# Second layer: GpSimd waits for its scatters to land, behind every four

### Which function is being tuned?

```python
def _L1_ffn_ref(x, Wr, br, ln_g, ln_b, W1, b1, W2, b2):
    ...
    xt = x.reshape(N, D)                     # N = 8192, D = 128
    logits = xt @ Wr + br                    # 8 experts
    probs = jax.nn.softmax(logits, axis=-1)
    top_p, top_idx = jax.lax.top_k(probs, TOP_K)          # 2
    weights = top_p / top_p.sum(axis=-1, keepdims=True)
    ...
    xn = (xt - mu) * jax.lax.rsqrt(var + LN_EPS)
    xe = xn[None, :, :] * ln_g[:, None, :] + ln_b[:, None, :]
    h = jax.nn.gelu(jnp.einsum('end,edh->enh', xe, W1) + b1[:, None, :], approximate=False)   # 512 hidden
    y = jnp.einsum('enh,ehd->end', h, W2) + b2[:, None, :]
    ...
    out = (weights[:, :, None] * sel).sum(axis=1)          # of the two chosen
...
x = x + _L1_ffn_ref(_layernorm(x, axis=-1), ...)
```

### What does the change do?

Where the last two batches are routed between the blocks of the second layer, the scatters are issued in groups of four, and behind each group GpSimd waits until all scatters of that batch so far have landed. Behind the output scatters of every block with an odd number GpSimd waits until these two have landed. The first layer, and the batches that are routed during the attention, are as before.

```diff
+    def pool_scatter_landed(pool, c):
+        for k in range(2):
+            for t in range(0, NT, 4):
+                pool_scatter(pool, c, k, t, t + 4)
+                pool.wait_ge(s_sc[c % RB], 256 * (c // RB) + 16 * (k * NT + t + 4))
...
@@ pool_blocks
             for r in range(TT):
                 pool.indirect_dma_start(y_d.rearrange("n k d -> (n k) d"), ...).then_inc(s_ys[i % YB], 16)
+            if last and i % 2:
+                pool.wait_ge(s_ys[i % YB], 16 * TT * (i // YB + 1))
             between(i)
...
@@ second layer, GpSimd, between
                 if i == 4:
-                    R.pool_scatter(pool, B - 2, 0)
-                    R.pool_scatter(pool, B - 2, 1)
+                    R.pool_scatter_landed(pool, B - 2)
...
                 if i == 13:
-                    R.pool_scatter(pool, B - 1, 0)
-                    R.pool_scatter(pool, B - 1, 1)
+                    R.pool_scatter_landed(pool, B - 1)
```

More of the change, by code:

```diff
@@ L423, in router @@
     R.act_normalise, R.act_copy, R.act_evacuate, R.act_logits, R.act_prefix = act_normalise, act_copy, act_evacuate, act_logits, act_prefix
-    R.row = row
+    R.row, R.pool_scatter_landed = row, pool_scatter_landed
     R.s_k, R.s_br, R.s_lgr, R.s_exd, R.s_pf = s_k, s_br, s_lgr, s_exd, s_pf
```

### What does the profiler show before the change?

The page is one execution under the profiler, slowest core; times in us unless marked ns, Lnnn a source line. Parts: engine busy times, 40 slices in busy tenths (PEclk is TensorE's granted clock), DMA queues, the critical chain, the costliest instruction groups (busy, mean ns, idle before and its releaser), DMA issues.

```text
span 1705.8 us, 33759 instructions
## 1 busy us (share of the span) xinstructions
PE 1124.7 (66%) x11463; PEld 1051.9 (62%) x11463; DVE 1164.2 (68%) x2786; ACT 1118.5 (66%) x1842; POOL 827.9 (49%) x666
## 2 busy tenths in 40 slices
PE   3787777746546664257778677767674675799970
PEld 2777677745435653146767677666673665689960
DVE  5788888856434452779999999999992724344534
ACT  5576666545435662089899999998953563678850
POOL 1114555566665564200330577677764635555550
PEclk8888888877668996568799888888975978799995
DMA  8655491144436661721221232232215544577727
GB/s 278 234 194 177 152 244 63 56 141 127 127 118 179 198 185 44 253 97 64 99 90 64 78 126 80 100 95 94 83 44 162 177 130 146 158 245 255 221 92 276
DMA packets 126268, 244.95 MB, mean 144 GB/s; under 512 B 28680, under 2 KB 77077, under 8 KB 123025
## 3 DMA queue, kind: packets, MB, share of 16 engines
q1 hardware_dynamic: 108816, 207.08, 38.9%
q0 software_dynamic: 17280, 35.70, 6.1%
HBM read 190.46 MB, written 60.37 MB: 147 GB/s over the span
## 4 chain that ended last, share of the span: by engine, by line
DVE 19%; PE 17%; issue 12%; ACT 5%; another core or an unknown queue 3%; DMA 2%; SPq 1%; POOL 0%; DVEq 0%; ACTq 0%; POOLq 0%
PE g_bp L558 6%; DVE g_late L1615 5%; ACT g_late L1847 3%; PE g_bp L1783 2%; DVE g_parts L1632 2%; DVE g_late L1626 2%; DMA g_late<-y_dram 2%; PE g_bp L548 1%; PE g_bp L550 1%; PE g_bp L549 1%; PE g_misc L538 1%; DVE g_early L1597 1%; PE g_ap L548 1%; DVE g_early L1553 1%
## 5 line engine op out<-in xcount | busy, mean ns | idle before, releaser
L1847 ACT ACTIVATE g_late<-g_late,g_steep 128x1024 fp8e4<-128x1024 f32 x400 | 420.9, 1138 | 22.0 <-issue 22.0
L194 POOL DMA_INDIRECT xs_dram<-r_row,r_pos x256 | 315.4, 1232 | 134.2 <-issue 76.3
L490 POOL DMA_INDIRECT y_dram<-g_parts,g_early x142 | 144.5, 1018 | 140.7 <-DVE g_parts L511 94.0
L490 POOL DMA_INDIRECT y_dram<-spare,early x142 | 142.3, 1002 | 107.0 <-DVE spare L511 67.0
L1033 PE MATMUL attout<-V,late 128*128 128x129 f32 x1024 | 153.0, 312 | 27.3 <-DVE late L855 27.3
L1783 PE MATMUL g_bp<-g_early,g_late 128*128 128x102 bf16 x2048 | 120.7, 230 | 74.4 <-DVE g_late L1626 74.4
L1783 PEld LDWEIGHTS g_bp<-g_early,g_late 128*128 128x128 fp8e4 x2048 | 116.7, 111 | 81.5 <-issue 81.4
L1783 PE MATMUL g_bp<-g_late 128*128 128x102 bf16 x2048 | 122.3, 231 | 65.4 <-DVE g_late L1626 64.5
L1783 PEld LDWEIGHTS g_bp<-g_late 128*128 128x128 fp8e4 x2048 | 118.1, 112 | 71.5 <-issue 71.2
L1033 PEld LDWEIGHTS attout<-V,late 128*128 128x128 f32 x1024 | 144.2, 224 | 28.3 <-DVE late L855 28.3
L182 POOL TENSOR_TENSOR r_pwo<-r_pwi,r_pwc 128x16 f32<-128x16 f32 x16 | 50.9, 3181 | 143.9 <-DVE r_pwi L239 143.8
(11 more groups left out here) (300 smaller groups left out, 3285.3 us busy)
## 6 DMA issues: line engine op xcount, KB each, us to landing
early<-in_adj SPq DMA_DIRECT2D x64, 512.0 KB, 6.7
g_late<-rows_dram SPq DMA_DIRECT2D x64, 512.0 KB
g_early<-pk_dram SPq DMA_DIRECT2D x45, 579.0 KB
early<-pk_dram SPq DMA_DIRECT2D x71, 322.0 KB
rest<-pk_dram SPq DMA_DIRECT2D x26, 579.0 KB
early<-xs_dram SPq DMA_DIRECT2D x71, 144.0 KB
g_early<-xs_dram SPq DMA_DIRECT2D x71, 144.0 KB
mask_dram<-mask SPq DMA_DIRECT2D x16, 512.0 KB
```

Source lines behind the costliest of these rows:

```text
L194: pool.indirect_dma_start(rows_d, bass.IndirectOffsetOnAxis(ap=pos[:, c % 2, k, t:t + 1], axis=0), row[:, c % RB, k, t, :], None, bounds_c ...
L490: pool.indirect_dma_start(y_d.rearrange("n k d -> (n k) d"), bass.IndirectOffsetOnAxis(ap=Xb[:, i % XB, r, D:D + 1].bitcast(U32), axis=0), ...
L1847: ins = act.activation(near[:, k % 3, j, :], s_row[:, k % 3, :], ACT.Relu, scale=STEEP, bias=steep[:, s, j, h:h + 1], saturate=False)
```

### How fast was the old version?

| | |
|---|---|
| time, median of 3 runs | 1706.1 us (1703.17 to 1708.93) |
| the profiled execution's own time | 1707.51 us |
| its span | 1705.8 us |
| TensorE busy | 1124.7 us (66%) |
| VectorE busy | 1164.2 us (68%) |
| ScalarE busy | 1118.5 us (66%) |
| GpSimd busy | 827.9 us (49%) |
| routing scatters (L194), 256 | 315.4 us |
| second layer's output scatters (L490), 142 | 144.5 us, from 1327.7 to 1657.4 |
| mean granted TensorE clock | 0.824 |

### What did the forecast say?

Long scatter runs were taken to stall the other engines, leaving 14.2 + 12.5 + 14.1 = 40.8 us of TensorE unused; with a quarter still lost, about 31 us come back. Forecast 1676 us, 8 times in 10 between 1656 and 1702.

### Faster or slower?

New time over old: 1.0131, so slower.

The kernel with the change takes 1730.29 us (median of 10 runs, 1724.11 to 1736.18), the kernel before, timed beside it, 1706.12 us. The ratio is 1.0131, with a 95% interval of 1.0105 to 1.0158: slower by 1.3%. The profiled execution after has a span of 1730.8 us.

What follows compares the result with a forecast made beforehand.

Steps and rivals of the forecast that it cites:

- GpSimd keeps up and works off its backlog: Second layer's experts: with pauses GpSimd stays within the 7.5 us of two blocks and clears about seven blocks' backlog by the end.
- Four scatters with their landing: GpSimd's cost of one group and its pause: about 3 x 1.27 + 2.1 + 0.3 = 6.2 us.
- The backlog: Output scatters waiting on GpSimd in the second layer's experts, put at about seven blocks, worked off by the end.
- The pace: Time for two blocks of the experts, 7.5 us, from 75 scatters in 140 us.
- The routing itself: Routing of a batch with pauses takes 25 us instead of 20, with slack before its blocks are loaded.
- The step that held: A long unbroken run of scatters holds up something the other engines need; a pause behind every four lets it through.
- about 31 us come back: Gain from the stalled stretches' 40.8 us of unused TensorE time, all on the path that sets the end.
- a quarter of the unused time would stay: Runs of four scatters still cost about a quarter of the 40.8 us of TensorE unused in the stalled stretches.
- the same three stretches: Windows of 20, 20 and 18 us in the scatter runs, with 14.2, 12.5 and 14.1 us of TensorE unused.
- The way to the other side: Landing under load takes 4 us, GpSimd needs 8.1 us for two blocks and limits from the last routing on: about 1714 us.
- the supply of instructions: Guess at what a long unbroken run of scatters holds up for the other engines; offered with "perhaps", no size.

### Why was the prediction wrong?

**The main cause.** The pauses behind every second block's outputs make GpSimd the limit of the experts. Issuing four scatters and waiting for their landing takes it 7.7 us for two blocks (from block 20 to block 66 it takes 177.8 us, in 23 rounds), which is more than the 7.4 us that the same blocks take where the same wait instructions stand but never pause, so the backlog of the routing is never worked off. Against those waits without pauses GpSimd was 8.2 us late when it started block 14, the first behind the second routing (1464.05 instead of 1455.83 us), and 18.9 us late at its last scatter (1681.78 instead of 1662.91 us). TensorE finished its last matmul at 1647.7 us, and GpSimd started its last scatter 34.0 us later; in the kernel before this distance was 4.5 us. With only the pauses of the routing kept, the kernel took 1706.4 us, as before; with only the pauses behind blocks, 1732.4 us. With every wait instruction in its place but none that pauses it took 1710.3 us beside 1709.7 us of the kernel before.

**The sum, in its parts.** Beside that kernel whose waits never pause (span 1708.1 us in its profile), the change (1730.8 us) ends TensorE's work 10.5 us earlier (1647.7 instead of 1658.2 us), lets GpSimd's last scatter start 34.0 instead of 4.7 us after it, which is 29.3 us, and the rest behind that takes 49.0 instead of 45.2 us, 3.8 us more: 29.3 + 3.8 - 10.5 = 22.6 us, the difference of the spans but for rounding. The 3.8 us are not put down to the change, as the kernel before had 48.4 us there. Beside the kernel before itself TensorE ends 5.2 us earlier, the distance to the last scatter is 29.6 us longer, and the rest takes 0.6 us more: 29.6 + 0.6 - 5.2 = 25.0 us, the difference of those spans.

**The step that failed: "GpSimd keeps up and works off its backlog".** Four scatters with their landing were put at 6.2 us, with 2.12 us from the last one's start to its landing. That landing was read from the very last scatter of the execution, when no load was running. Among the loads of weights and rows the landing took up to 5.07 us in the chain of waits, and GpSimd's idle time behind a group had a median of 2.5 us over 43 pauses, 118 us in all, where the estimate had about 1.45 (2.12 - 0.97 + 0.3). So two blocks took 7.7 us and not 6.2. The loads are not all of it: when they were over and the landing took 2.14 us, a round still took 6.74 us (from 1672.27 to 1679.01 us), mostly because GpSimd issued again 0.76 us after the landing and not 0.3. The Trainium skill, page "DMA: Bandwidth & Descriptors", section "Anatomy of one DMA — SWDGE (gpsimd) path", puts a fixed cost of some 2.0 us on every such transfer; the trace agrees at the end, 2.12 to 2.25 us, and shows up to more than twice that under load.

**The backlog was put too small, the pace to keep about right.** The pace was taken as 7.5 us for two blocks from the kernel before; where the waits never pause it was 7.4. But the backlog, put at about seven blocks, was twelve when GpSimd came out of the second routing at 1464 us: every result buffer was full, and VectorE waited 7.7 us for one. Each error in the landing counted once for each of some 28 pairs still to come. The routing itself, put at 25 us for a batch and covered by slack, took 30.8 and 29.1 us, and TensorE waited 7.7 us for rows whose load needed block 14's scatters, which stood behind it.

**The step that held, and its gain.** That a pause lets the other engines go on was right. ScalarE's waits for an unnamed signal ("remote") from 1340 to 1480 us (us in total, times, longest), first in the kernel before, then in the one after:

```profile
ACT rest L595 <- remote: 43.9, 7, 9.4
ACT XTh L579 <- remote: 4.7, 2, 2.4
```

```profile
ACT XTh L587 <- remote: 0.3, 1, 0.3
```

That about 31 us come back was right as well, up to 1480 us: TensorE had then done 248 matmuls more than with waits that never pause, 30 us of work. That a quarter of the unused time would stay was a guess, and it came out: in the same three stretches, which answer to one another only roughly, 9.1 us are unused instead of 40.8. TensorE gave back 151 of the 248 matmuls by 1645 us, 102 of them by 1520 us. The loads of rows had to wait for GpSimd's scatters eighteen blocks earlier: 31.4 us in ten waits from 1520 us on, where the kernel before has no such wait. TensorE's longest single wait there, 6.4 us, was for rows whose load stood behind nine other transfers in SyncE's queue, which are there in every kernel; the kernel before waited 1.1 us at that place. By which of its short waits, under 1.4 us each from 1520 us on, the pace of GpSimd otherwise reached TensorE was not followed. The 10.5 us by which TensorE still ended earlier were lost in the 34 us behind it.

**The way to the other side** that the prediction named, GpSimd as the limit from the last routing on at about 8.1 us for two blocks, is what happened; the pace was 7.7 us, and its time of about 1714 us was 16 us too low. It counted from the last routing on, and the chain of waits runs through GpSimd from 1364 us already, in the routing of the batch before: those sixteen scatters took 30.8 us from the first start to the last, instead of 19.2 us, and the outputs that piled up meanwhile came on top.

**What the stall is, stays open.** The prediction guessed at the supply of instructions. The trace speaks against it. The Trainium skill, page "Runtime: NRT & Kernel Launch", section "Instruction fetch mechanics", says that each engine's sequencer fetches its instructions in pages through a DMA queue of its own. The DMA queues of the kernel before, from 1430 to 1465 us (packets, MB, share of 16 engines), show one such packet:

```profile
q0 software_dynamic: 828, 1.82, 15.2%
q1 hardware_dynamic: 519, 1.22, 11.1%
q14 instruction: 1, 0.01, 0.1%
```

ScalarE was let go five times in that stretch (at 1435.67, 1445.53, 1448.33, 1457.42 and 1463.73 us), and the packet, at about 1437 us, stands just behind the first. In each of these stalls it is ScalarE that starts late, with gaps of 2.3 to 9.4 us behind work that the profile shows as done. Two of them (timeline of ScalarE before):

```profile
1445.53 0.47 ACT L595 ACTIVATE rest<-g_ap,g_early 128x256 f32<-128x256 f32 x1 [9.38 <-remote]
1448.33 0.56 ACT L579 ACTIVATE XTh<-g_misc,rest 128x256 fp32r<-128x256 f32 x1 [2.33 <-remote]
```

A bound on the scatters in flight doesn't free it: with waits that leave at most the four before in flight, and that pause GpSimd hardly at all behind blocks, the kernel took 1705.7 us, and ScalarE stalled for 10.9 and 12.1 us. What GpSimd's unbroken issuing takes from it was not found.

### What carries over to other kernels?

A wait for landing on an engine that issues in order costs that engine the time from issue to landing, each time, in full (here 2.5 us idle behind each group, as a median); it is free only while that engine's whole round, issue and landing under load, stays clearly below the pace of the work that it serves. With pauses behind every fourth block GpSimd ended as close behind TensorE (4.6 us) as in the kernel before. Read the landing where the loads run, not from the last transfer of the execution. And when a stall off an engine's own work is taken away, ask who sets the pace next: 30 us of TensorE's time were won here, and lost again because the engine that pauses could no longer follow.

### What did the runs show of the hardware?

- A long unbroken run of indirect scatters by GpSimd, at 1.28 us each, holds up ScalarE, though the DMA engines are far from full (a share of 0.12 in one of the stretches, 0.44 and 0.45 in two others); why was not found. In the second layer, behind the last routing, runs of four cost it 0.7 us in 163 us, runs of eight 27.0 us in the same stretch, and an unbroken run of 26 had gaps of 10.9 and 12.1 us.
- GpSimd's record of a scatter ends at 0.97 us, its landing comes 2.12 us (no loads) to 5.07 us (among loads) after the start. The Trainium skill, page "Perfetto Trace Analysis", section "DMA Instruction — SWDGE (GPSIMD)", says that such a record ends when the descriptors are written and not when the data has moved; the two numbers agree with that.
